# A recurrence of 6250 steps: the order of TensorE's matmuls and of VectorE's state updates inside a step

## What was changed

In TensorE's queue `ogate(0, 0, 2)` moves ahead of the first two `ifg`; `ifg(1, 1, 2)` is issued before `ifg(0, 1, 2)`; the wait for `h3_ready[0]` with `ifg(0, 0, 0)` moves up between them, ahead of the wait for `h2_ready[1]`; and `ifg(1, 1, 1)` moves from behind the signal `ifg_made[0]` to ahead of the wait for `h3_ready[1]`. In VectorE's queue `state3(0)` moves ahead of `state2(1)`. No instruction is added or removed.

```
                     pe.wait_ge(h1_ready[0], t + 1)
+                    ogate(0, 0, 2)
                     ifg(0, 0, 2)
                     ifg(1, 0, 2)
-                    ogate(0, 0, 2)
                     pe.wait_ge(h2_ready[0], t + 1)
                     ifg(0, 0, 1)
                     ifg(1, 0, 1)
                     pe.wait_ge(h1_ready[1], t + 1)
+                    ifg(1, 1, 2)
+                    pe.wait_ge(h3_ready[0], t + 1)
+                    ifg(0, 0, 0)
                     ifg(0, 1, 2)
-                    ifg(1, 1, 2)
                     pe.wait_ge(h2_ready[1], t + 1)
                     ifg(0, 1, 1)
-                    pe.wait_ge(h3_ready[0], t + 1)
-                    ifg(0, 0, 0)
+                    ifg(1, 1, 1)
                     pe.wait_ge(h3_ready[1], t + 1)
                     ifg(0, 1, 0).then_inc(ifg_made[0], 1)
-                    ifg(1, 1, 1)
                     ifg(1, 0, 0)
                     ifg(1, 1, 0).then_inc(ifg_made[1], 1)
@@
                     state1(0)
                     state2(0)
                     state1(1)
+                    state3(0)
                     state2(1)
-                    state3(0)
                     state3(1)
```

## What the kernel has to compute

```
x_proj = einsum('btd,gd->btg', x, W_ih) + b_ih + b_hh      # 4*256 gates
def step(carry, xp):
    h, c = carry
    gates = xp + h @ W_hh.T
    i, f, g, o = split(gates, 4)
    c = sigmoid(f) * c + sigmoid(i) * tanh(g)
    h = sigmoid(o) * tanh(c)
    return (h, c), h
```

## Baseline

| | |
|---|---|
| median of 3 runs | 17256.1 us (17253.7 to 17256.5) |
| the profiled execution's own time | 17256.1 us |
| span of the profiled execution | 17254.2 us |
| LSTM stage, first to last sum_ifg | 4078.7 to 17051.4 us |
| matmuls with whh | 300,000 = 48 x 6250 |
| TensorE's granted clock in the stage | 0.50 |

### Profiler output for the unedited kernel

One profiled execution on the slowest core, in us unless ns is written; L12 is line 12 of the kernel. 1 busy time (PEld: TensorE's weight loads), 2 busy tenths in 40 slices (PEclk: granted clock), 3 DMA queues, 4 the chain that ended last, 5 costly groups with the idle time before them and its releaser, 6 DMA issues. The chain is left out here.

```text
span 17254.2 us, 934188 instructions
## 1 busy us (share of the span) xinstructions
PE 12654.0 (73%) x375188; PEld 11653.6 (68%) x375188; DVE 10871.4 (63%) x90503; ACT 5907.3 (34%) x38649; POOL 2587.8 (15%) x1609
## 2 busy tenths in 40 slices
PE   1333344466888888888888888888888888888886
PEld 1222233345888888888888888888888888888885
DVE  2333211127777777777777777777777777777776
ACT  0000000024444444444444444444444444444443
POOL 0888888810000000000000000000000000000000
PEclk9666666675555555555555555555555555555555
DMA  3444444420000000000000000000000000000000
GB/s 103 72 72 72 68 68 68 68 73 21 1 1 1 1 1 1 1 1 1 1 1 1 1 1 1 1 1 1 1 1 1 1 1 1 1 1 1 1 1 16
DMA packets 938625, 317.06 MB, mean 18 GB/s; under 512 B 750941, under 2 KB 908138, under 8 KB 938596
## 3 DMA queue, kind: packets, MB, share of 16 engines
q0 software_dynamic: 435200, 207.54, 8.0%
q1 hardware_dynamic: 503396, 109.17, 3.2%
HBM read 150.06 MB, written 150.93 MB: 17 GB/s over the span
## 5 line engine op out<-in xcount | busy, mean ns | idle before, releaser
L1230 PE MATMUL bank<-hrest,whh 128*128 128x1 bf16 (+1 forms) x300000 | 9062.1, 166 | 2010.7 <-DVE hrest L1363 2010.7
L1230 PEld LDWEIGHTS bank<-hrest,whh 128*128 128x128 bf16 x300000 | 8538.3, 104 | 2568.5 <-DVE hrest L1363 2568.0
L1304 ACT ACTIVATE gates<-zi 128x3 f32<-128x3 f32 x12500 | 2583.1, 207 | 7641.0 <-DVE zi L1342 7430.5
L1342 DVE TENSOR_REDUCE zi<-bank 128x3 f32<-128x9 f32 x12500 | 2089.1, 167 | 2704.0 <-PE bank L1230 2247.8
L1230 PE MATMUL bank<-xsteps,wih 128*128 128x15 bf16 (+1 forms) x60048 | 2713.7, 174 | 0.0
L1312 ACT ACTIVATE tc<-gates 128x1 f32<-128x1 f32 x12500 | 2435.1, 195 | 0.0
L1308 ACT ACTIVATE og<-zo 128x1 f32<-128x1 f32 x12500 | 2424.6, 195 | 0.0
L1230 PEld LDWEIGHTS bank<-xsteps,wih 128*128 128x128 bf16 x60048 | 2279.8, 104 | 0.0
L1368 DVE TENSOR_TENSOR hrest<-hrest 128x1 f32<-128x1 f32 x12500 | 1986.0, 159 | 432.9
L1363 DVE SCALAR_TENSOR_TENSOR hrest<-og,tc 128x1 f32<-128x1 f32 x12500 | 1952.6, 156 | 338.2
L1347 DVE TENSOR_REDUCE zo<-bank 128x1 f32<-128x3 f32 x12500 | 2003.6, 161 | 0.0
(11 more groups left out here) (169 smaller groups left out, 3561.6 us busy)
## 6 DMA issues: line engine op xcount, KB each, us to landing
ht<-acc_d SPq DMA_DIRECT2D x100, 250.0 KB
xsteps<-x_d SPq DMA_DIRECT2D x1252, 7.5 KB, 1.7
U<-hrest SPq DMA_DIRECT2D x1250, 5.0 KB, 1.7
acc_d<-zero SPq DMA_DIRECT2D x24, 796.9 KB
rows<-xn_d,staged_i POOLq DMA_INDIRECT x800, 4.0
acc_d<-sums,target POOLq DMA_INDIRECT x800, 6.1
x_d<-x SPq DMA_DIRECT2D x25, 375.0 KB, 2.3
xall<-in_x SPq DMA_DIRECT2D x5, 1250.0 KB
```

The lines of the kernel that those rows point to most:

```text
L1230: return nc.tensor.matmul(to, w, v, start=start, stop=True, skip_group_check=True)
L1304: nc.scalar.activation(gates[:, k, 0:6:2], zi[:, k, :], ACT.Tanh).then_inc(ifg_act[k], 1)
L1342: nc.vector.tensor_reduce(zi[:, k, :], gi[k][b][:, s], axis=AX.X, op=ALU.add)\
```

## A guess before measuring

The prediction took a ring of waits from step to step as the bound: 0.081 us later ifg_made[0] less 0.016 slack, taken as 0.064 us over 6250 steps, adds 400 us to 17256.1, giving 17,656 us; range 17,550 to 17,795.

## Timing with the edit

Change in run time: +2.3%.

The changed kernel takes 17651.2 us (median of 4 runs, 17641.5 to 17658.8); the kernel before took 17254.9 us in the 4 runs beside it. The ratio is 1.0229, 95% interval 1.0217 to 1.0242: **2.3% slower**, 396 us. The forecast was 17656 us, with a range of 17550 to 17795.

The account below looks back on a forecast made before the run.

Parts of the forecast that it names:

- A ring of latencies: Each step needs the last one's state; signals, not TensorE's 84% busy share, set the 2.076 us period.
- The count from 28 to 31 at 0.0269 us each: TensorE's stream: ifg_made[0] comes with the 31st matmul, not the 28th, so 0.081 us later.
- Room of 0.016 us: The way from ifg_made[0] through zi, gates, uv and tc is 0.016 us shorter than the ring through og(0).
- the rival that counted only starts: Only tc(0)'s start counts, 4.13 to 4.178, its end moves no more: 0.048 us per step, 17,556 us; 6 in 100.
- VectorE overlapping zo(0) and uv(0): On VectorE uv(0) can start at 3.968 before zo(0) ends, as today's row with 3.90 shows.
- The rival with 17794 us: VectorE makes late uv(0) wait for zo(0): 0.086 us per step; 7 in 100 together with the whole-0.081 case.
- No new stall: TensorE's 48 loads stay at 1.37 us; rival stall at the 17th matmul: 17,844 us, 4 in 100.
- the cover named for it: TensorE's dense stream covers the inner waits; without VectorE's edit, state3(0) arrives at 3.02 and stalls it by 0.10 us.
- all inner waits get looser: TensorE's waits for the state updates get looser by up to 0.08 us, but held nobody: cost and gain 0.
- The rival that half 0 has room enough to hide it: Later ifg_made[0] hides under og(0) if room passes 0.081 us: 17,256 us, 3 in 100; faster, 2 in 100.
- The late state1(0): At a block's start state1(0) comes 0.31 after tc(0), not 0.22; the 0.064 us passes through whole.
- The doubt of 0.02 us in TensorE's stream: Row rounding could hide up to 0.02 us per step of inner waits; looser h3_ready[1] might return 125 us.

Follow-up runs that it names:

- one line alone: Kernel before with only ifg(1, 1, 1) moved ahead of the h3_ready[1] wait, so the 31st matmul raises ifg_made[0]: 17653.6 us, ratio 1.0228.
- 34th: Kernel before with ifg(1, 1, 1) and ifg(1, 0, 0) ahead of the h3_ready[1] wait, so the 34th matmul raises ifg_made[0]: 18144.1 us, ratio 1.0516.
- the run with both signals late: Kernel before with ifg_made[0] raised by the 31st matmul instead of the 28th and o_made_[0] by the 45th instead of the 42nd: 17754.4 us, ratio 1.0290.
- the 29th matmul: Kernel before with one matmul of ifg(1, 1, 1) moved ahead of the h3_ready[1] wait, so the 29th raises ifg_made[0]: 17311.5 us, ratio 1.0034.
- the changed kernel with its one line back: Changed kernel with ifg(1, 1, 1) again behind the signal ifg_made[0], which the 28th matmul then raises: 17258.3 us, ratio 1.0001.

## Looking back

### Why the prediction was right

- *What bounds the step.* A ring of latencies does, and not the 84% of TensorE. The runs show it: the same instructions take from 17253 to 18241 us by their order alone.
- *The count from 28 to 31 at 0.0269 us each.* zi(0) moved by 0.08, and one line alone gives 17653.6 us. The size was a little high: with o_made_[0] three matmuls later the runs give 0.080 and not 0.081, or 0.0267 each.
- *Room of 0.016 us.* The bend of the curve gives 0.017 (31st: 0.080 less 0.0633; 34th: 0.160 less 0.1427). In the change itself it is 0.080 less 0.0634. This term came from an instruction's start and its duration together: the start of tc(0) moved by 0.04 to 0.05 in the rows (0.047 on average over the steps of the two traces) and its duration by 0.016, and the rival that counted only starts (17556 us) falls.
- *How much of the closeness is luck.* The mechanism and its terms hold, but 5 us of 17656 is closer than the working could promise. The starts have two decimals, and 0.005 us in one of them is 31 us in the sum. As written, 0.081 less 0.016 is 0.065 or 406 us; the 0.064 comes from the rounded start of state1(0).
- *VectorE overlapping zo(0) and uv(0).* In the changed step uv(0) starts at 10002.13 and zo(0) would end at 10002.14, which decides little; but uv(1) starts at 10002.29, 0.07 after zo(1), which takes 0.15, and in the run with both signals late uv(0) starts at 10005.12, 0.08 behind a zo(0) of 0.16. The rival with 17794 us falls. The Trainium skill (VectorE: DVE Perf Modes, The DRAIN you can't avoid) states that the next operation starts only once the pipeline is empty, and this isn't seen between these instructions of one to nine elements per partition. The prediction took only this half of it: the same section says that a next operation that is not held back starts earlier, and with that the rows agree.
- *No new stall, and the cover named for it.* The 48 loads stayed at 1.37; without VectorE's edit the stall is 0.10, as the prediction had it, for 590 us. That all inner waits get looser was not so by the prediction's own numbers: for h3_ready[0] the margin goes from 0.06 (3.02 against 3.08 for the 23rd matmul) to 0.05 (2.87 against 2.92 for the 17th). It still held nobody.
- *The rival that half 0 has room enough to hide it.* It falls with the 29th matmul, which already costs.
- *Where a step missed.* The late state1(0), which the prediction put at a block's start, is found at one block start of two, which changes nothing in the sum. og(1) was put 0.09 behind tc(0) and tc(1) another 0.11; measured are 0.11 and 0.10. The spacing follows the instruction ahead: behind a tc(0) that its operand started (203 ns) the next start is 0.11 later, behind a short one 0.09 to 0.10. The sum of the two came out, and it lay off the ring. The doubt of 0.02 us in TensorE's stream, to be freed by the looser waits, gave nothing: VectorE's edit alone and the changed kernel with its one line back are both at 1.000.

### What to carry to other kernels

In a loop bound by latency, count how many instructions stand ahead of each signal, and how much room the way behind each signal has; an instruction moved ahead of a signal costs its place in the stream (0.027 us here) once the room of that way is used up. Before loosening a wait, look whether it holds anybody: here the waits for the state's parts held nobody, and the move that loosened them put three matmuls ahead of the signal that did count. Where two ways meet at one instruction, moving the signal of the way that has room earlier gives nothing, and losses on both don't add.

### What the runs showed of the hardware

An instruction of one column on ScalarE took 186 to 187 ns where the queue started it and 203 to 204 where its operand did. The difference is real time at the end and not only in the record: of the 0.064 us per step, 0.016 are this, and starts alone would give 0.048. A second wait put in front of sum_ifg(0), for the semaphore of a store, delayed it by 0.07 us, even though the engine idles 0.36 us before it in the other steps. On VectorE, instructions of one to nine elements per partition started as early as 0.07 to 0.08 us behind the start of the one ahead, which took 0.15 to 0.16.
